# Loading each image of x by one transfer of 2 KB descriptors instead of two of 1 KB

## The diff under test

The two transfers of an image, each of 256 columns (1 KB of a row in one descriptor) become one of 512 columns (2 KB). For images 2 and on it is issued once all four quarters of the H part of the image two back are done; before, the first half was issued after two quarters. The store of m is issued behind the whole load instead of between its halves. The H part of an image waits once, at its first quarter, for the whole image, and no longer for each half.

```diff
--- before.py
+++ after.py
@@ -245,7 +245,7 @@
         dve_chain = sem("dve_chain")
         ready = sem("ready")
 
-        x_landed = [[sem(f"x_landed{i}{h}") for h in range(2)] for i in range(PB)]
+        x_landed = [sem(f"x_landed{i}") for i in range(PB)]
         m_stored = [sem(f"m_stored{i}") for i in range(2)]
         tail_in = sem("tail_in")
         tail_stored = sem("tail_stored")
@@ -317,13 +317,11 @@
 
         @block.sync
         def _(sp):
-            def load_image(i, u, h):
-                cols = slice(W // 2 * h, W // 2 * h + W // 2)
-                sp.dma_start(x_in[:, u, :, cols], x_img[i, :, :, cols]).then_inc(x_landed[u][h], 16)
+            def load_image(i, u):
+                sp.dma_start(x_in[:, u], x_img[i]).then_inc(x_landed[u], 16)
 
             sp.dma_start(bands[:].rearrange("p q f n -> p (q f n)"), c_bands[:, 0:nb]).then_inc(bands_in, 16)
-            for h in range(2):
-                load_image(0, 0, h)
+            load_image(0, 0)
             sp.dma_start(sums[:].rearrange("p q f s n -> p (q f s n)"), c_bands[:, nb:nb + ns]).then_inc(sums_in, 16)
             for dst, src in ((up_w[:], c_up), (rows_f[:], c_rows),
                              (mean_sel[:], c_mean), (spread_in, c_spread), (minus_low[:], c_low)):
@@ -338,8 +336,7 @@
             sp.dma_start(m_dram[:, 0, :], zero_row[:]).then_inc(pads_out, 16)
             sp.dma_start(m_dram[:, MPAD - 1, :], zero_row[:]).then_inc(pads_out, 16)
 
-            for h in range(2):
-                load_image(1, 1, h)
+            load_image(1, 1)
             sp.wait_ge(ready, WREADY)
             sp.dma_start(tail_band[:], c_bands[0:TP, nb + ns:]).then_inc(tail_in, 16)
             for r in range(TROWS):
@@ -354,12 +351,10 @@
             def image(p, k, store=True):
 
                 i = XB * p + k
-                sp.wait_ge(h_done, NB * (i - PB) + NB // 2)
-                load_image(i, k % PB, 0)
+                sp.wait_ge(h_done, NB * (i - PB) + NB)
+                load_image(i, k % PB)
                 if store:
                     store_m(i - M_LAG, (k - M_LAG) % 2)
-                sp.wait_ge(h_done, NB * (i - PB) + NB)
-                load_image(i, k % PB, 1)
 
             for i in range(PB, 2 * XB):
                 image(0, i, store=i >= M_LAG)
@@ -473,8 +468,8 @@
         def _(pe):
             def h_ready(i4, k, q):
 
-                if q % 2 == 0:
-                    pe.wait_ge(x_landed[k][q // 2], 16 * i4 + 16)
+                if q == 0:
+                    pe.wait_ge(x_landed[k], 16 * i4 + 16)
                 if not (isinstance(i4, int) and PB * i4 + k == 0):
                     for c in (q, q + 1):
                         pe.wait_ge(h_copied[c], PB * i4 + k)
```

## The program it belongs to

```python
aW, dW = _dwt_last(x)                 # [..., 259] each
_, u_LH = _dwt_axis(aW, -2)
u_HL, _ = _dwt_axis(dW, -2)
gm = jnp.sqrt(u_LH ** 2 + u_HL ** 2 + 1e-08)
g = 1.0 / (1.0 + gm ** 2 / _K ** 2)
up = lambda t: jax.image.resize(t, (B, C, H, W), method='linear')
u_k = x + up(g * u_LH) + up(g * u_HL)
y = jnp.einsum('bchw,oc->bohw', u_k, conv_w) + conv_b[None, :, None, None]
t = jnp.moveaxis(y, 1, -1)
mu = jnp.mean(t, axis=-1, keepdims=True)
var = jnp.mean((t - mu) ** 2, axis=-1, keepdims=True)
t = (t - mu) / jnp.sqrt(var + _LN_EPS) * ln_w + ln_b
return jnp.moveaxis(jax.nn.relu(t), -1, 1)
```

## The kernel as it stood

| | |
|---|---|
| median of 3 runs | 1982.58 us (1981.89 to 1990.95) |
| profiled execution | 1983.96 us, span in the trace 1982.3 us |
| granted TensorE clock, mean | 0.979 |
| busy: PE / PEld / DVE / ACT / POOL | 95% / 71% / 76% / 72% / 29% |
| q1 (the queue of SyncE): packets, MB | 235320, 377.36 |
| DMA, mean | 260 GB/s |

### One profiled run, no edit

The page is one execution under the profiler, slowest core; times in us unless marked ns, Lnnn a source line. Parts: engine busy times, 40 slices in busy tenths (PEclk is TensorE's granted clock), DMA queues, the critical chain, the costliest instruction groups (busy, mean ns, idle before and its releaser), DMA issues.

```text
span 1982.3 us, 134048 instructions
## 1 busy us (share of the span) xinstructions
PE 1885.4 (95%) x55256; PEld 1398.0 (71%) x55256; DVE 1499.3 (76%) x2804; ACT 1421.4 (72%) x2341; POOL 573.0 (29%) x1054
## 2 busy tenths in 40 slices
PE   4899999999999789999999999999999999999994
PEld 4899999999999756666666666666666666666661
DVE  1688888888888637787777777777777777777776
ACT  1788888888888657677676777767767677776772
POOL 0000000000000004444544444444444444445444
PEclk8899999999999989999999999999999999999996
DMA  8688888888888588888888888888889888888864
GB/s 185 200 270 274 276 271 275 276 271 273 276 273 272 142 211 257 281 275 273 277 272 281 272 268 286 269 276 278 277 268 277 278 273 282 273 270 273 281 202 120
DMA packets 285567, 514.42 MB, mean 260 GB/s; under 512 B 36696, under 2 KB 200792, under 8 KB 285528
## 3 DMA queue, kind: packets, MB, share of 16 engines
q1 hardware_dynamic: 235320, 377.36, 63.9%
q0 software_dynamic: 50208, 136.52, 19.9%
HBM read 343.07 MB, written 170.66 MB: 259 GB/s over the span
## 4 chain that ended last, share of the span: by engine, by line
PE 66%; DMA 13%; issue 12%; DVE 4%; POOL 2%; SPq 1%; POOLq 1%; DVEq 0%; ACT 0%
PE banks L492 17%; PE banks L503 14%; DMA out_dram<-z 11%; PE banks L619 11%; PE banks L639 8%; PE banks L654 7%; PE banks L680 6%; PE banks L669 4%; POOL out_dram L442 2%; DVE z L979 1%; DVE z L1032 1%; DMA y<-in_x_dram 1%; DVE vr L999 1%; POOLq L442 1%; DMA m_rows<-m_scratch 1%
## 5 line engine op out<-in xcount | busy, mean ns | idle before, releaser
L442 POOL DMA_DIRECT2D out_dram<-z x1038 | 566.8, 547 | 708.3 <-DVE z L979 445.6
L816 ACT ACTIVATE y_sq<-banks,b_cent 128x512 f32<-128x512 f32 x520 | 357.9, 688 | 250.7 <-PE banks L654 250.7
L503 PE MATMUL banks<-sums,x_rows 64*64 64x70 f32 x16384 | 514.0, 224 | 16.7 <-issue 16.7
L492 PE MATMUL banks<-bands,y 64*64 64x70 f32 x16384 | 489.7, 225 | 30.5 <-issue 21.6
L492 PEld LDWEIGHTS banks<-bands,y 64*64 64x64 f32 x16384 | 460.8, 134 | 48.6 <-issue 38.7
L503 PEld LDWEIGHTS banks<-sums,x_rows 64*64 64x64 f32 x16384 | 467.5, 132 | 22.3 <-issue 17.7
L619 PEld LDWEIGHTS banks<-w_rows,m_rows 128*64 128x64 f32 x6240 | 338.9, 138 | 151.2 <-issue 151.0
L1032 DVE TENSOR_TENSOR z<-banks,y 128x512 f32<-128x512 f32 x520 | 357.4, 687 | 116.3 <-PE banks L680 86.8
L619 PE MATMUL banks<-w_rows,m_rows 128*64 128x128 f32 x6240 | 401.9, 278 | 12.3 <-DVE w_rows L972 7.4
L820 ACT ACTIVATE y<-banks,b_scaled,lnw_col 128x512 f32<-128x512 f32 x520 | 403.2, 775 | 0.0
L654 PEld LDWEIGHTS banks<-up_w,q_sb 64*64 64x64 f32 x12480 | 274.2, 133 | 144.8 <-issue 144.8
(11 more groups left out here) (39 smaller groups left out, 1361.1 us busy)
## 6 DMA issues: line engine op xcount, KB each, us to landing
x_rows<-in_x_dram SPq DMA_DIRECT2D x526, 256.0 KB, 5.3
out_dram<-z POOLq DMA_DIRECT2D x1038, 128.0 KB, 5.2
y<-in_x_dram SPq DMA_DIRECT2D x256, 512.0 KB, 4.3
m_rows<-m_scratch SPq DMA_DIRECT2D x260, 259.0 KB, 5.4
m_scratch<-m_out SPq DMA_DIRECT2D x128, 259.0 KB, 4.3
sums<-in_bands_dram SPq DMA_DIRECT2D x1, 536.0 KB, 6.4
x_rows<-in_spread_dram SPq DMA_DIRECT2D x1, 512.0 KB
m_scratch<-m_out POOLq DMA_DIRECT2D x12, 32.4 KB, 7.0
```

The lines of the kernel that those rows point to most:

```text
L442: pool.dma_start(out[b, :, bass.ds(low + g, 1), :].rearrange("c h w -> c (h w)"), z[g * C:(g + 1) * C, u if r >= 0 else 1 - u, t, :]).then ...
L492: last = nc.tensor.matmul(h_bank(q)[HB * c:HB * c + HB, :, HB * k + at:HB * k + at + n], x_in[rows, s, k, P * q + HB * c:P * q + HB * c + HB],
L503: last = nc.tensor.matmul(w_bank(v)[HB * c:HB * c + HB, :, HB * (k // 2) + at:HB * (k // 2) + at + QW], hfilt[rows, s % 2, q, 1 - f, P * b ...
L816: nc.scalar.activation(y_sq[:, k % (2 * VB), :], y_bank(k), ACT.Square, bias=b_cent[:]).then_inc(ysq_done, 1)
```

## Timing with the edit

New time over old: 1.041, so slower.

The change makes the kernel slower: 2071.24 us, median of 4 runs (2054.86 to 2072.93), against 1983.53 us; the ratio is 1.041, with a 95% interval of 1.038 to 1.044. The forecast of 1983.5 us missed, and so did its range, which ended at 1998. The ratios of the experiments are to the kernel before as it was measured beside them: 1988.27 us beside the first four, 1986.76 us beside the last two.

A forecast was written before the change was run, and what follows sets the result against it. The prediction took TensorE to bound stage one, the only stage changed, with the later load still landing in time. Sum: 1982.6 + 0 + 1 = 1983.5 us, range 1979 to 1998.

The forecast's parts named there:

- What bounds the stage: Stage one: TensorE, busy 539.88 of 550 us, bounds it; transfers matter only if late, so next to nothing to gain.
- The time that is left for the load: Stage one, from the single load's issue to the H part that needs its buffer: 5.5 to 5.7 us.
- The flight of 1 MB: Stage one, single load from issue to landing: 4.4 to 4.9 us, leaving 0.6 to 1.3 us of slack.
- The mechanism of the slower side: Stage one: load and store end together, the load's flight sets a 5.0 us period, not 4.8; 2008 us; slower 0.21.
- The store: Stage one, store of m issued some 0.6 us later: lands before m_out's next write, can stretch the load towards 5.5 us.
- The start: First image: its H part begins some 2 us later, mostly in front of later waits; +1 us.

The follow-up runs named there:

- the first four: Against the changed kernel: store ahead, 1.051; four buffers, 1.405. Against the kernel before: both halves issued late, 1.028; that with one wait, 1.047.
- the last two: The changed kernel loading half of each image's bytes from image 2 on, 1973.89 us; the kernel before with one wait for both halves, 2002.4 us.

## Looking back

### Why the prediction was wrong

The prediction was that the later load of x still lands before TensorE wants it for the H part (the first filtering of an image, which reads x), so that a kernel bound by TensorE at 98% of stage one would not notice.

**What bounds the stage, before: right.** In the kernel before, TensorE was busy 539.88 of 550 us and waited for no transfer.

**The time that is left for the load: right.** It was put at 5.5 to 5.7 us. In the changed kernel a buffer goes round in the flight of its load plus 4.05 us (landing at 311.09, next issue at 315.14), and must do so in two images, 9.6 us: 5.55 are left.

**The flight of 1 MB: the step that failed.** It was put at 4.4 to 4.9 us (1.05 MB at 300 to 350 GB/s and 1.4 us around them), at most towards 5.5 beside the store. It measured 6.7 us in the median, 5.2 to 8.3 in all. The rate was read from a stretch in which two half loads and a store overlapped, the first of them issued 1.3 us ahead of the last. The single load of 1 MB doesn't move at that rate at first. The DMA lines of the changed kernel from 308.5 to 318.1 us (40 slices of 0.24 us; a load is issued at 309.60 and takes 5.8 us) show it:

```profile
GB/s 343 387 374 185 125 99 60 26 43 107 120 22 94 128 367 410 316 213 282 290 341 410 410 410 394 390 358 259 194 22 0 0 102 162 9 102 213 247 51 0
```

Over the slices 9 to 14 (310.4 to 311.9 us) the engines move 22 to 128 GB/s, 86 in the mean; only then, 2.3 us after the issue, do they come to 213 to 410, until 315.2 us. With half the bytes at the same place the flight was 3.8 us: 0.5 MB more cost 2.9 us, about 180 GB/s. In a kernel with four image buffers, whose DMA engines moved only 114 GB/s in all, 1 MB took the same 6.7 us, and a load there moved at some 144 GB/s for 1.9 us when the store ahead of it was through but for a few packets; so contention isn't what made it long. Nor is it that a load starts on empty engines: with half of the bytes the load started so too, and the engines came to 333 GB/s within 1.8 us of its issue. Why 1 MB at once starts slowly no run shows. The Trainium skill, DMA: Bandwidth & Descriptors, section Anatomy of one DMA, fits a transfer issued by GpSimd as 2.0 us plus its bytes at 436 GB/s, which as an estimate would be 4.4 us here; the trace of these transfers, issued by SyncE, disagrees with 6.7.

**The mechanism of the slower side: named, with a wrong price.** The prediction gave 2008 us for a load that comes late, at a chance of 0.21, from a flight of 5.8 us and a period of the flight less 0.8 us. The period is half of the sum of the flight and 4.05 us, since the two buffers take turns: 5.8 would give 4.93, and 6.7 gives 5.38. Measured were 5.47 to 5.5. The loads on the chain of waits, some 40 of the 100 between 100 and 650 us, are the longer ones: 7.0 us in the mean, which gives 5.5. In place of the 2008 us given for this side, the kernel took 2071.

**The store: the landing missed, the effect right.** It was said that the store, pushed back, still lands before VectorE writes m_out again. It landed 7.2 us after its issue, and VectorE waited 89.7 us for it. Yet with the store issued ahead of the load that wait was gone, and the kernel took 2087.4 us instead of 2071.2. Its added time is about what its load's longer flight, 7.0 us instead of 6.7, gives (0.15 us for each of 126 images, 19 us as an estimate). In the changed kernel itself the chain of waits holds the load of x (50.3%) and no store: VectorE was only late behind a TensorE that was itself waiting for x.

**The start: right, as far as it can be read.** The first image, waited for as a whole, was said to begin some 2 us later and to cost 1 us. In the profiled executions, one of each kernel, its H part began at 6.98 us, against 5.12 before, and TensorE's next stretch of work at 21.16, against 20.03.

**The main cause.** A load of 1 MB that can't be issued before all of the H part is done has a flight of 6.7 us where 5.55 fit, and TensorE stands still until it lands. Shown by three runs: with half of the bytes and all else as in the change, the kernel took 1973.9 us (0.993 of the kernel before); with the two old transfers of 1 KB descriptors, issued late and waited for together, 2084.4 us (1.047); with these two and their two separate waits 2042.4 us (1.028), where the wait of VectorE for the late store had a part in the loss too (25.7% of the chain of waits). The single wait with the loads at their old places cost 0.75% (2002.4 us). So the descriptors of 2 KB are not the cause. It is the splitting by columns that mattered: it let one half go 1.3 us sooner, and let TensorE start before the other had landed. Whether one transfer of 2 KB descriptors is a little better than two of 1 KB at the same late place (1.041 and 1.047, the intervals touch) stays open. So does why half of the bytes left the kernel 0.7% faster than before; the gain lies in stage one, where from 100 to 640 us TensorE made 29253 matmuls, against 28788 before, in the same busy time (529.78 and 530.06 us), with the DMA engines' share at 0.56 and not 0.86.

### What to carry to other kernels

With two buffers in turns the check is one sum: flight of the load, plus the time from its landing to the next issue into that buffer, against two periods. Take the flight from a transfer of that size in the trace, or from two sizes, and not from the rate of a stretch in which several transfers overlap: that rate gave 4.4 to 4.9 us here, and 6.7 were measured. Splitting a load along the dimension in which its buffer comes free and is wanted again buys slack that larger descriptors do not give back, and a long wait of another engine in the list is a cause only if taking it away moves the time.

### What the runs showed of the hardware that was not expected

- A transfer of SyncE into 128 partitions, with descriptors of 2 KB: 512 KB landed 3.8 us after the issue, 1 MB after 6.7 us. In the load of 1 MB followed above, the engines together moved 22 to 128 GB/s for 1.4 us before they came to 367 and more; in one of 512 KB they were at 333 GB/s within 1.8 us of the issue.
- Packets of 2 KB gave no clear gain over packets of 1 KB: from 100 to 650 us the kernel before had 273 GB/s at a DMA share of 0.87, the changed one 239 at 0.80, which is 314 and 299 GB/s for each full share. With the two transfers of 1 KB descriptors both issued late and waited for together it was 235 at 0.84, or 280. So at the same late place 2 KB did 7% better for each busy share, and the kernel's time (1.041 and 1.047) hardly shows it.
- A loop of TensorE over four images instead of two made the kernel take 2811.0 us (1.405): waits of up to 5.7 us with no releaser in front of the H part (58 of them, 190.8 us in all), and 105 packets of the instruction queue (1.72 MB) in 550 us. Two images had no such packets in that window.
